# Last norms, additions and a weight's split moved into the first attention steps of a four-block kernel

**Trace summary.** The page is one execution under the profiler, slowest core; times in us unless marked ns, Lnnn a source line. Parts: engine busy times, 40 slices in busy tenths (PEclk is TensorE's granted clock), DMA queues, the critical chain, the costliest instruction groups (busy, mean ns, idle before and its releaser), DMA issues.

```text
span 1575.1 us, 21341 instructions
## 1 busy us (share of the span) xinstructions
PE 1455.0 (92%) x7252; PEld 1189.2 (76%) x7252; DVE 1020.4 (65%) x2048; ACT 821.7 (52%) x1571; POOL 725.1 (46%) x963
## 2 busy tenths in 40 slices
PE   5999999879999999999999997599899999999996
PEld 4888788757787878787878775477688888888884
DVE  6888789677888788888888876445333423424233
ACT  4666557468878787878787763321221213212221
POOL 4788546543455554545454445122334333243332
PEclk9999999989999999999999999799999999999998
DMA  7555023220002020202020201332010010110100
GB/s 204 138 153 135 21 94 107 96 92 1 1 1 81 1 81 1 81 1 81 1 81 1 101 1 54 94 100 67 2 54 33 21 53 0 54 53 0 53 27 27
DMA packets 46205, 88.51 MB, mean 56 GB/s; under 512 B 2720, under 2 KB 3744, under 8 KB 46112
## 3 DMA queue, kind: packets, MB, share of 16 engines
q1 hardware_dynamic: 42416, 79.98, 14.9%
q0 software_dynamic: 3696, 7.34, 2.9%
HBM read 62.14 MB, written 25.17 MB: 55 GB/s over the span
## 4 chain that ended last, share of the span: by engine, by line
PE 74%; DVE 13%; POOL 4%; issue 4%; ACT 3%; DMA 2%; SPq 0%; POOLq 0%; DVEq 0%
PE f_inner L57 23%; PE context L1618 13%; PE f_down L2044 9%; PE context L57 7%; PE score L57 5%; PE turned L1653 5%; PE score L854 3%; DVE g_ptl L1542 2%; PE context L1681 2%; PE context L1679 2%; DVE g_neg_max L1528 2%; PE turned L57 1%; DVE f_wl L1968 1%; PE f_inner L2016 1%; POOL g_prob L1246 1%
## 5 line engine op out<-in xcount | busy, mean ns | idle before, releaser
L1246 POOL TENSOR_SCALAR g_prob<-g_prob,g_inv_sum 128x512 f32<-128x512 f32 x256 | 177.9, 695 | 308.7 <-DVE g_inv_sum L1533 308.6
L57 PE MATMUL f_inner<-f_xth,f_wh 128*128 128x512 f32 x704 | 281.3, 400 | 15.6 <-DVE f_wl L1968 12.7
L57 PE MATMUL f_inner<-f_xtl,f_wh 128*128 128x512 f32 x704 | 279.6, 397 | 0.0
L1878 ACT ACTIVATE f_silu<-f_inner,f_inner_scale 128x512 f32<-128x512 f32 x88 | 60.8, 691 | 413.9 <-PE f_inner L57 413.9
L1937 DVE SCALAR_TENSOR_TENSOR f_hidden<-f_inner,f_inner_scale,f_silu 128x512 f32<-128x512 f32 x88 | 66.0, 750 | 313.8 <-PE f_inner L57 313.8
L1826 POOL TENSOR_TENSOR f_hl<-f_hidden,f_hh 128x512 fp32r<-128x512 f32 x88 | 127.9, 1454 | 297.1 <-DVE f_hh L1943 297.1
L1528 DVE TENSOR_REDUCE g_neg_max<-score 128x1 f32<-128x512 f32 x256 | 175.4, 685 | 83.5 <-PE score L57 82.3
L1360 ACT ACTIVATE g_prob<-score,g_neg_max 128x512 f32<-128x512 f32 x256 | 177.3, 693 | 99.4 <-DVE g_neg_max L1528 97.3
L1542 DVE TENSOR_TENSOR g_ptl<-turned,g_pth 128x512 fp32r<-128x512 f32 x256 | 173.9, 679 | 15.2 <-ACT g_pth L1408 13.4
L1653 PE MATMUL turned<-identity,g_prob 128*128 128x128 f32 x1024 | 155.9, 275 | 25.9 <-DVE g_ptl L1542 25.9
L57 PEld LDWEIGHTS f_inner<-f_xth,f_wh 128*128 128x128 f32 x704 | 133.3, 189 | 54.3 <-DVE f_wl L1968 17.3
(11 more groups left out here) (231 smaller groups left out, 3401.3 us busy)
## 6 DMA issues: line engine op xcount, KB each, us to landing
xt<-x_t SPq DMA_DIRECT2D x16, 512.0 KB, 5.8
x_mixed<-x_resident SPq DMA_DIRECT2D x8, 1024.0 KB, 4.3
x_pair<-x_mixed SPq DMA_DIRECT2D x8, 1024.0 KB, 8.0
g_res<-x_mixed SPq DMA_DIRECT2D x8, 1024.0 KB, 6.5
x_attended<-g_res SPq DMA_DIRECT2D x8, 1024.0 KB, 5.2
x_pair<-x_attended SPq DMA_DIRECT2D x8, 1024.0 KB, 5.6
x_resident<-x SPq DMA_DIRECT2D x7, 1024.0 KB, 12.6
factor_sum<-factors POOLq DMA_DIRECT2D x7, 1024.0 KB, 10.6
```

The lines of the kernel that those rows point to most:

```text
L57: last = nc.tensor.matmul(out, lhsT, rhs, start=(n == 0), stop=(n == len(pairs) - 1))
L1246: nc.gpsimd.tensor_scalar(prob[:, at, :], prob[:, at, :], inv_sum[:, at:at + 1], 1.0, ALU.mult, ALU.mult).then_inc(prob_ready, 1)
```

**Old kernel.**

| what | value |
|---|---|
| time, median of 3 runs | 1576.61 us (1574.97 to 1576.76) |
| profiled execution: time, span | 1577.04 us, 1575.1 us |
| TensorE matmul busy | 1455.0 us, 92% |
| VectorE busy | 1020.4 us, 65% |
| ScalarE busy | 821.7 us, 52% |
| GpSimd busy | 725.1 us, 46% |
| mean granted clock of TensorE | 0.976 |
| last map product, first attention step | about 322 us of the span |

**Reference program.**

```python
def _L0_ffn_ref(x, factors, bias):
    mixed = jnp.einsum('btd,rde->bte', x, factors)
    return mixed / math.sqrt(rank) + bias

def _L1_attn_ref(x, norm_scale, split_scale, Wq, Wk, Wv, Wo):
    nrm = jnp.linalg.norm(x, axis=-1, keepdims=True) * d ** (-0.5)
    h = norm_scale * x / (nrm + EPS) * split_scale
    q, k, v = h @ Wq.T, h @ Wk.T, h @ Wv.T          # 8 heads of 64; k, v: 2 heads
    scores = jnp.einsum('bghsd,bgtd->bghst', q, k) / np.float32(np.sqrt(dh))
    attn = jax.nn.softmax(scores, axis=-1)
    out = jnp.einsum('bghst,bgtd->bghsd', attn, v)   # heads side by side again
    return x + out @ Wo.T

x = x + _layernorm(_L0_ffn_ref(_layernorm(x), L0_ffn_factors, L0_ffn_bias))
x = x + _layernorm(_L1_attn_ref(_layernorm(x), norm_scale, split_scale, Wq, Wk, Wv, Wo))
```

**Patch.**

- VectorE's four additions of the last map batch are gone; GpSimd makes them, one each in the attention steps u = 1 to 4 of the first batch. ScalarE's four norms of that batch stand in steps 0 to 3, behind the exponential.
- The output weight's high part (ScalarE) is copied in four pieces, one each in steps 14, 16, 18, 20, and its low part (GpSimd) in four pieces one step later each; a semaphore `wo_lo` lets the first output product wait for them. The buffers of this weight and of the probabilities (`pth`, `ptl`) change places.
- VectorE takes the statistics of the attention's first batch behind map batches 4 and 5 instead of 5 and 6; the low parts of the key and value weights go behind batch 6 (two of four) and into batch 7 (two).

```diff
--- before.py
+++ after.py
@@ -228,7 +228,7 @@
         mix_ready, mixed_ready, m_own_obn, m_ostats, m_opool, m_oscales = (
             map_sem("mix_ready"), map_sem("mixed_ready"), map_sem("own_obn"), map_sem("ostats"), map_sem("opool"),
             map_sem("oscales"))
-        m_normed, m_added, m_last_added = map_sem("normed"), map_sem("added"), map_sem("last_added")
+        m_normed, m_added = map_sem("normed"), map_sem("added")
         stored = [map_sem(f"stored{b}") for b in range(B)]
         s.mixed_stored, s.first_map = stored, Shared()
         s.first_map.mix_ready, s.first_map.mixed_ready, s.first_map.lo_ready = mix_ready, mixed_ready, m_lo_ready
@@ -276,7 +276,7 @@
                     fetch(sp, "stored")
 
             def store_last():
-                sp.wait_ge(m_last_added, T)
+                sp.wait_ge(m_added, B * T)
                 sp.dma_start(rows_of(x_out, B - 1), s.x[:, (B - 1) * T:, :]).then_inc(stored[B - 1], 16)
 
             rest.store_last = store_last
@@ -402,7 +402,7 @@
                     map_add(B - 2, t)
                 map_output_scales(B - 1)
 
-            rest.pool_body, rest.pool_end = map_body, map_end
+            rest.pool_body, rest.pool_end, rest.add = map_body, map_end, map_add
 
         @block.scalar
         def _(act):
@@ -809,8 +809,8 @@
                         map_tile_stats(b + 1, 2 * t + 1)
                         if t == 1:
                             map_stats(b + 1)
-                    if b == 7:
-                        key_value_weights_lo(t)
+                    if b == 7 and t < 2:
+                        key_value_weights_lo(2 + t)
                     mixed_of(b - 1, t)
                     map_tile_output_stats(b - 1, t)
                 map_output_stats(b - 1)
@@ -819,20 +819,17 @@
                 if b in (4, 5):
                     query_weights_lo(2 * (b - 4))
                     query_weights_lo(2 * (b - 4) + 1)
-                if b in (5, 6):
-                    attention_tile_stats(2 * (b - 5))
-                    attention_tile_stats(2 * (b - 5) + 1)
+                if b in (4, 5):
+                    attention_tile_stats(2 * (b - 4))
+                    attention_tile_stats(2 * (b - 4) + 1)
+                if b == 6:
+                    key_value_weights_lo(0)
+                    key_value_weights_lo(1)
 
             for b in range(1, B):
                 map_body(b, b % 2)
 
-            def map_last_add(t):
-                dve.wait_ge(m_normed, (B - 1) * T + t + 1)
-                x = s.x[:, (B - 1) * T + t, :]
-                nc.vector.tensor_tensor(x, x, normed[:, t, :], ALU.add).then_inc(m_last_added, 1)
-
             rest.mixed_of, rest.tile_output_stats, rest.output_stats = mixed_of, map_tile_output_stats, map_output_stats
-            rest.last_add = map_last_add
 
         @block.tensor
         def _(pe):
@@ -975,6 +972,9 @@
 H = (5, 6, 10, 11)
 CONVERT = (20, 24, 32, 39)
 SHARE, SHARE_BESIDE_OUT = 8, 4
+
+LAST_MAP = (0, 1, 2, 3)
+OUTPUT_WEIGHTS = (14, 16, 18, 20)
 
 
 def side_schedule():
@@ -1101,8 +1101,8 @@
     g.kh, g.kl = sb("kh", [P, 2, GROUPS, N], F32R), sb("kl", [P, 2, GROUPS, N], F32R)
     g.v = sb("v", [P, 2, T, GROUPS, 2 * DH], F32R)
     g.q = sb("q", [P, HEADS, N], F32R)
+    g.pth, g.ptl = sb("pth", [P, 2, T, N], F32R), sb("ptl", [P, 2, T, N], F32R)
     g.woh, g.wol = sb("woh", [P, T, N], F32R), sb("wol", [P, T, N], F32R)
-    g.pth, g.ptl = sb("pth", [P, 2, T, N], F32R), sb("ptl", [P, 2, T, N], F32R)
     g.v_lo_part = sb("v_lo_part", [DH, 2, N])
     g.var, g.power, g.exponents = sb("var", [P, 2, T]), sb("power", [P, 2, T]), sb("exponents", [P, 2, T])
     g.shift = sb("shift", [P, T])
@@ -1117,7 +1117,8 @@
         return s.stack.enter_context(nc.semaphore("a1_" + name))
 
     g.features_ready, g.wq_hi, g.wq_lo = sem("features_ready"), sem("wq_hi"), sem("wq_lo")
-    g.wkv_hi, g.wkv_lo, g.wo_hi = sem("wkv_hi"), sem("wkv_lo"), sem("wo_hi")
+    g.wkv_hi, g.wkv_lo = sem("wkv_hi"), sem("wkv_lo")
+    g.wo_hi, g.wo_lo = sem("wo_hi"), sem("wo_lo")
     return g
 
 
@@ -1281,14 +1282,21 @@
             keep_scales(0, 0)
             rest.pool_body(B - 1)
             rest.pool_end()
-            pool.wait_ge(own.wo_hi, 1)
-            nc.gpsimd.tensor_tensor(wol[:, :, :], total[:, :, :], woh[:, :, :].bitcast(F32), ALU.subtract)
+
+            def output_weights_lo(k):
+                pool.wait_ge(own.wo_hi, k + 1)
+                nc.gpsimd.tensor_tensor(wol[:, k, :], total[:, k, :], woh[:, k, :].bitcast(F32),
+                                        ALU.subtract).then_inc(own.wo_lo, 1)
 
             def step(b, p, u, first, last, drain):
 
                 if u > 0 or not first:
                     if not drain or u == 0:
                         normalise(b * UNITS + u - 1, u + 3)
+                if first and u - 1 in LAST_MAP:
+                    rest.add(B - 1, LAST_MAP.index(u - 1))
+                if first and u - 1 in OUTPUT_WEIGHTS:
+                    output_weights_lo(OUTPUT_WEIGHTS.index(u - 1))
                 for m, at in enumerate(CONVERT):
                     if at + 1 == u and not drain:
                         lo_of_output(b, m)
@@ -1364,6 +1372,11 @@
                 act.wait_ge(out_ready, head + 1)
 
                 nc.scalar.copy(v_lo_part[:, hd % 2, :], output[hd % 2][HALF[1], :]).then_inc(part_ready, 1)
+
+            def output_weights_hi(k):
+                if k == 0:
+                    act.wait_ge(rest.mix_ready, B * T)
+                nc.scalar.copy(woh[:, k, :], total[:, k, :]).then_inc(own.wo_hi, 1)
 
             def norm(b, t):
                 if t == 0:
@@ -1391,11 +1404,6 @@
             hi_of(-1, 1, "v")
             hi_of(-1, 1, "q0")
             repeat_k_lo(-1, 1)
-            act.wait_ge(rest.mix_ready, B * T)
-            nc.scalar.copy(woh[:, :, :], total[:, :, :]).then_inc(own.wo_hi, 1)
-            for t in range(T):
-                rest.norm(B - 1, t)
-
             def step(b, p, u, first, last, drain):
                 g = b * UNITS + u
                 turn_u = u - TURN_LAG
@@ -1412,6 +1420,10 @@
                         hi_of(b, p, name)
                 if not drain:
                     exp(g, u, first)
+                if first and u in LAST_MAP:
+                    rest.norm(B - 1, LAST_MAP.index(u))
+                if first and u in OUTPUT_WEIGHTS:
+                    output_weights_hi(OUTPUT_WEIGHTS.index(u))
                 done = u - OUT_LAG - 1
                 if done % T == 0 and not (first and done < 0) and not (drain and done >= 0):
                     v_lo_of(b * HEADS + done // T, done // T)
@@ -1517,9 +1529,6 @@
             lo_of(-1, 1, "q0")
             mixed_of(3)
             rest.output_stats(B - 1)
-            for t in range(T):
-                rest.last_add(t)
-
             def step(b, p, u, first, last, drain):
                 g = b * UNITS + u
                 if not drain:
@@ -1603,6 +1612,8 @@
                     pe.wait_ge(side_free, side_use(b, "h3") + 1)
                 if name == "wo0" and start == 0:
                     pe.wait_ge(ol_ready, (b + 1) * T)
+                    if b == 1:
+                        pe.wait_ge(own.wo_lo, T)
                 for m in range(start, end):
                     k, n, bank_cols = m // 3 % T, m % 3, slice(0, N)
                     if name == "v":
```

**Forecast.** TensorE was taken to set the whole kernel's pace (92% busy), but at the join VectorE's four additions. Terms: 8.0 + 1.0 + 2.6 + 1.6 - 1.4 = 11.8 us less, so 1564.8 us, range 1560.5 to 1569.5.

**Effect.** About level: a run takes 0.47% less time than it did.

The changed kernel takes 1568.94 us (median, 1567.62 to 1571.06), the kernel before 1576.61 us (1574.97 to 1576.8): 7.7 us less, ratio 0.9953 with a 95% interval of 0.9942 to 0.9964, which lies below 1: it is faster. The profiled execution took 1568.97 us, its span is 1567.0 us.

The account below looks back on a forecast made before the run.

Parts of the forecast that it names:

- the term for what the added work costs: In the first attention steps, ScalarE's norms may delay exponentials and GpSimd's split pieces stretch VectorE's steps; GpSimd has room: minus 1.4 us.
- The join: Before the first attention step, the first row maximum no longer waits for VectorE's additions; TensorE's idle time shrinks by 8.0 us.
- a half clock that should go: Behind the join's gap, at 334 to 338 us, TensorE runs at half clock; part of that comes back, 1.0 us.
- The map: Before the join, early statistics end GpSimd's idle time, 2.6 us; TensorE's shorter gap mostly avoids the half clock, 1.6 us.
- The split in pieces: In the attention steps, GpSimd's pieces of the weight's split can stretch VectorE's steps; counted within the minus 1.4 us.
- The path to the other side: Norms, additions and both split halves all land in chains binding each step: 14.5 us against 13.2 gained, 1578 us; slower 0.02.

**Why the prediction held in direction and range, and where its size was off.**

The change was forecast at 11.8 us and brought 7.7 (1576.61 to 1568.94 us). The direction and the two places of the gain were right, and the time lies in the range, 0.6 us inside its upper end; the term for what the added work costs was three times too small. "Lead" below is by how much an instruction starts earlier than the same one in the kernel before, in one profiled execution of each.

**The main cause of the gain.** VectorE no longer stands before the first attention step with four additions, for which it had waited on ScalarE's norms, and one of which was held up by GpSimd. The first row maximum came 9.2 us after the last map statistics and now comes with them; TensorE's wait for its third score fell from 8.29 to 0.21 us. With norms and additions put back ahead of the steps, and only the weight's split left within them, the gap was 6.0 us and the kernel took 1571.64 us. So 3.2 of the 8.9 us that the join gains are the addition held up by the wide split, and 5.7 us the norms and additions themselves.

**The join, forecast 8.0 us and 1.0 us for a half clock that should go: 8.9 measured** at the first maximum (a lead of 12.0 us, less 3.1 us at the last map statistics). That this is near the forecast sum of 9.0 is partly luck. All of the 8.9 us lie ahead of the first step, where 8.0 were counted. The clock's 1.0 us did not come on balance: it was 1.00 in the first steps, where before it was 0.50 up to 338 us, and the lead grew by 0.15 us only from the first step to step 6. With ScalarE's norms left out it grew by 0.83 us, so the norms took most of what the clock gave. Then the clock fell to 0.50 later, from 337 to 344 us.

**The map, forecast 2.6 + 1.6 us: a lead of 3.1 at the last map statistics, of which 2.4 come from the change.** GpSimd's idle time of 2.72 us before the scales went as forecast, and TensorE resumed 2.41 us earlier at full clock. Only some 0.7 us came from the clock, because TensorE then waited 1.41 us for VectorE, before the next product. Together, counted from 280 us, this is 3.2 us. It has a price that the prediction did not count: between 254 and 280 us of the span, where the early statistics now stand in VectorE's queue, 0.8 us are lost, in all five kernels with early statistics and not in the one with the statistics put back. The other 0.7 us of the lead were there at 250 us, ahead of all that the change moves: the profiled execution of the kernel before had a stretch at the half clock at 182 us, the changed kernel's had none. With the statistics put back the kernel took 1572.42 us.

**The step that failed: added work, forecast at minus 1.4 us, cost 4.5 us.** The prediction said that GpSimd has room and that ScalarE's norms might delay the exponentials. In the main it was the other way round. GpSimd is idle for half of the time on average, but in steps 2 to 5 it also makes the scales of the next attention batch (4.35 us of small instructions, 1.67 and 1.02 of them the two powers). Two additions of 1.28 us stood ahead of the ends of these scales, the last scale came at 335.5 us, ScalarE waited 2.67 us for it with the copy of a transposed tile behind, and TensorE was busy for 3.2 of the 6 us from 332 to 338 us. With those two additions moved to steps 7 and 8 the scale came by 333.3 us, nothing of the lead was lost up to step 15, and the kernel took 1566.31 us; with the additions left out it took 1566.67 us. That is 10.9 and 10.6 us less than the kernel before, where the change itself brought 7.7. With ScalarE's norms left out it took 1570.44 us and lost the same 3.8 us of lead.

These 3.8 us are lost in steps 7 to 10: 1.9 by the maximum of step 7 (337.45 us), 0.7 more by step 8, 1.2 by step 10, and the clock was 0.50 from about 337 us. The first 2.6 us do not need the low clock. With the statistics put back, which shifts the whole in time, the lead also lost 2.6 us up to step 8, and the clock was 1.00 to that point. How the last 1.2 us divide between the wait and the clock, no run shows.

**The split in pieces.** The prediction feared that GpSimd's pieces would stretch VectorE's steps. No such loss shows: VectorE's subtractions beside them kept their length. What shows is 0.34 us at step 16 and 0.50 us at step 20, in every variant: ScalarE's pieces of 0.61 us at 354.07 and 362.48 us stand just before its copies of a low part (354.70 and 363.11 us), which others wait for. That is read from the trace; no run moved these pieces.

**The path to the other side** that the prediction named, all added work landing in chains that bind, was right in kind for two of the additions and wrong in sum: 4.5 us were given back, not 14.5. After step 20 the lead stays within 0.3 us up to the end of the attention (7.55 to 7.83).

**What to carry to other kernels.**

An engine's average share says little about whether it has room in a given step: list what its queue already holds in the steps where work is put, and put the new work behind whatever another engine waits for. Here the same two additions cost 3.8 us of the lead in steps 3 and 4 and nothing in steps 7 and 8. When a prologue is dissolved into a loop, check the gain at the first iteration and again some iterations later; a lead that shrinks shows where to look for what takes it. Check it ahead of the changed stretch too: here it was 0.7 us before anything that had been moved ran. And a wide instruction whose result is not urgent should not run beside short urgent ones of an engine that it can block.

**What the runs showed of the hardware.**

A VectorE addition with both operands in SBUF was held by a running GpSimd subtraction until that was over. GpSimd's instruction (128x2048, 4.57 us) ran from 325.60 to 330.17 us; the addition that began at 326.54 us took 4.18 us and ended 0.55 us behind it, and the next three took 0.68 us each. With the split made elsewhere and GpSimd idle the four took 2.81 us together. The Trainium skill, page "SBUF — State Buffer", section "SBUF: two separate sides", describes the port pair that both share as an exclusive lock, held for the whole instruction by whichever starts first. By that rule, the trace agrees: one addition of four was slow, by the rest of GpSimd's instruction, and not all four a little.

VectorE's subtractions with one operand in PSUM (`g_ptl<-turned,g_pth`) kept their mean of 679 ns in both kernels. The two that overlapped pieces of the split on GpSimd (1.31 us from 360.73 us, 1.28 us from 363.96 us) took 0.68 us (361.75 us) and 0.69 us (364.33 us). The Trainium skill, on the same page, in the section "Who interferes with whom", says that a VectorE instruction with at most one SBUF input, outside the modes that use both ports, does not contend with GpSimd; these two agree with it.

TensorE's granted clock stayed at 1.00 over a wait of 1.74 us in the map, where before it fell to 0.50 during one of 4.19 us. At the join it fell as well without one long wait: TensorE had been busy for 1.14, 1.10 and 0.97 us of three stretches of 2 us, of which the third was granted 0.74, and the next was granted 0.50. With the statistics put back it was busy for 0.74, 0.98, 1.13 and 0.96 us of four such stretches at 1.00, and the next was granted 0.76.
